# Binary experts as one written-out block, mixing steps taken in twos, halves of the signs added into halves of the columns

**Profile.** The page is one execution under the profiler, slowest core; times in us unless marked ns, Lnnn a source line. Parts: engine busy times, 40 slices in busy tenths (PEclk is TensorE's granted clock), DMA queues, the critical chain, the costliest instruction groups (busy, mean ns, idle before and its releaser), DMA issues. The chain is left out here.

```text
span 1334.0 us, 29788 instructions
## 1 busy us (share of the span) xinstructions
PE 1113.6 (83%) x11757; PEld 618.1 (46%) x11757; DVE 951.0 (71%) x2128; ACT 488.1 (37%) x943; POOL 244.7 (18%) x309
## 2 busy tenths in 40 slices
PE   4986489999999999999957899996795799678960
PEld 3321345556555555555546333332443544377750
DVE  0786468888888889898534455556245899489977
ACT  2210345455534344343414444443311144523225
POOL 0000820000010101001013000000000177777600
PEclk9998589999999999999955699998796567899995
DMA  6002210000000000000010254330102100001101
GB/s 224 12 10 75 72 44 2 2 2 3 2 3 14 7 3 2 3 2 3 13 58 10 56 107 88 75 65 19 39 17 64 13 9 10 10 9 10 8 2 33
DMA packets 54996, 40.02 MB, mean 30 GB/s; under 512 B 27459, under 2 KB 51523, under 8 KB 53844
## 3 DMA queue, kind: packets, MB, share of 16 engines
q1 hardware_dynamic: 49748, 36.57, 10.9%
q0 software_dynamic: 5120, 1.65, 1.5%
HBM read 14.67 MB, written 4.94 MB: 15 GB/s over the span
## 5 line engine op out<-in xcount | busy, mean ns | idle before, releaser
L1118 DVE CUSTOM_DVE_ANT_0 ps<-ps,arena 128x512 f32<-128x512 f32 (+3 forms) x384 | 209.0, 594 | 63.6 <-PE ps L896 62.6
L1064 ACT ACTIVATE arena<-ps 128x512 f32<-128x512 f32 (+1 forms) x320 | 160.0, 552 | 212.2 <-PE ps L921 212.1
L910 PE MATMUL ps<-arena 32*128 32x256 f32 (+3 forms) x1856 | 215.5, 352 | 2.8 <-ACT arena L1064 2.3
L896 PE MATMUL ps<-arena 32*128 32x512 f32 (+3 forms) x768 | 169.0, 536 | 9.9 <-DVE arena L1118 9.2
L910 PEld LDWEIGHTS ps<-arena 32*128 32x128 f32 (+1 forms) x1856 | 139.4, 185 | 72.5 <-issue 49.7
L1883 POOL DMA_INDIRECT arena<-node_table,arena x160 | 152.0, 950 | 55.1 <-issue 48.5
L1471 DVE TENSOR_SCALAR arena<-ps 128x704 bf16<-128x704 f32 x96 | 85.6, 891 | 79.1 <-PE ps L1414 79.1
L835 POOL TENSOR_SCALAR_AFFINE_SELECT arena<-arena 128x512 f32<-128x512 f32 (+1 forms) x72 | 41.5, 597 | 461.1 <-ACT arena L1064 414.1
L943 PE MATMUL ps<-arena 128*32 128x256 f32 (+3 forms) x1856 | 110.3, 322 | 0.9 <-POOL arena L835 0.3
L1451 ACT ACTIVATE arena<-ps 128x704 bf16<-128x704 f32 x96 | 72.2, 757 | 98.0 <-PE ps L1414 98.0
L947 PE MATMUL ps<-arena 128*32 128x256 f32 (+3 forms) x1856 | 106.0, 311 | 0.0
(11 more groups left out here) (301 smaller groups left out, 1787.7 us busy)
## 6 DMA issues: line engine op xcount, KB each, us to landing
arena<-arena SPq DMA_DIRECT2D x144, 88.0 KB, 2.2
arena<-in_L_tok_d_gamma_batched SPq DMA_DIRECT2D x4, 1024.0 KB, 9.7
arena<-node_table,arena POOLq DMA_INDIRECT x160, 2.3
arena<-xT SPq DMA_DIRECT2D x8, 264.0 KB, 4.1
xT<-in_L_ffn_edge_index SPq DMA_DIRECT2D x2, 1024.0 KB, 7.9
dT<-arena SPq DMA_DIRECT2D x12, 88.0 KB, 2.1
out_h<-h SPq DMA_DIRECT2D x3, 352.0 KB, 3.0
arena<-in_x SPq DMA_DIRECT2D x4, 256.0 KB, 8.6
```

The source lines that it names most:

```text
L896: last = pe.matmul(to[:, hd % 2, at:at + wd], qu[r, P * j:P * j + P], ku[r, lo:lo + wd], start=(at == 0), stop=True, skip_group_check=True)
L910: pe.matmul(to[0:r, hd % 2, at:at + wd], ku[d, P * j:P * j + r], qu[d, lo:lo + wd], start=(at == 0), stop=False, skip_group_check=True)
L1064: last = act.activation(to[:, x, 0:at + wd], src[:, x, 0:at + wd], ACT.Exp, scale=unit)
L1118: last = dve.tensor_tensor_reduce(tile, tile, distance[:, first:first + wd], 1.0, most if lo > 0 else -3e38, ALU.add, ALU.max, most)
```

**Timings so far.**

| what | value |
|---|---|
| median of 3 runs | 1339.36 us |
| the profiled execution | 1335.68 us, span 1334.0 us |
| TensorE busy over the span | 1113.6 us (83%) |
| VectorE, ScalarE busy over the span | 951.0 us, 488.1 us |
| L1414 mixing, x384 | 89.2 us busy, mean 317 ns |
| L1427 adding, x384 | 92.3 us busy, mean 324 ns |
| L1471 sign on VectorE, x96 | 85.6 us busy, mean 891 ns, idle before 79.1 us |
| L1451 sign on ScalarE, x96 | 72.2 us busy, mean 757 ns, idle before 98.0 us |
| L1397 loads of the stacks, x144 | 88.0 KB each, 2.2 us to landing |

**Task.**

```python
gate = sigmoid(einsum('hbi,ei->hbe', xh, proj_w) + proj_b) > 0.5     # 8 experts
w = einsum('hbe,heio->hbio', gate, weight)                          # a 64 x 64 matrix for each token
y = einsum('hbi,hbio->hbo', sign(xh), sign(w)) * scale
h = h + y
```

**Change tried.** Both blocks become one, written out without loops. The logits come in three groups of 11 tiles, eight buffers instead of two hold the gated signs, and the stacks are two buffers of two chunks each, whose loads can start while tiles are still being turned. TensorE mixes two steps and then adds two. The two products of an adding go to partitions 0 to 63 and 64 to 127 of the accumulator; at a chunk's end ScalarE copies the accumulator, TensorE joins the halves with one more product, and VectorE scales and keeps it. The 34 products of the identity stay, between the turning and the mixing.

```diff
-    NP = NG * 2
+    NAN, NS, THIRD = 8, 4, NT // 3
+    NCK, PR = N // CH, NG
+    STEPS = NCK * PR
     aT = ar.take(P, NQ * N, BF16).rearrange("p (q t) -> p q t", q=NQ)
-    an = [ar.take(P, IN * E, BF16) for _ in range(2)]
+    an = [ar.take(P, IN * E, BF16) for _ in range(NAN)]
...
-    stack = [ar.take(96, NG * CH, BF16).rearrange("p (g t) -> p g t", g=NG) for _ in range(3)]
+    stack = [ar.take(96, NG * 2 * CH, BF16).rearrange("p (g t) -> p g t", g=NG) for _ in range(2)]
...
+    total = [ar.take(P, CH, BF16) for _ in range(2)]
...
+            def load(double, lo, hi):
+                first = 2 * CH * double
+                sp.wait_ge(kept, (first + hi + P - 1) // P)
+                if double >= 2:
+                    sp.wait_ge(mixed, 2 * PR * (double - 1))
+                for s in range(3):
+                    for r in range(4):
+                        sp.dma_start(stack[double % 2].rearrange("p (q r) t -> p q r t", r=4)[32 * s:32 * s + 32, :, r, lo:hi],
+                                     aT[32 * r:32 * r + 32, :, first + lo:first + hi]).then_inc(first_stacked if hi == CH else stacked[double % 2], 16)
+            load(0, 0, CH)
+            load(0, CH, 2 * CH)
+            for double in range(1, NCK // 2):
+                load(double, 0, 2 * CH)
...
-            pe.wait_ge(loaded, 64)
-            for t in range(NT):
-                last = pe.matmul(ps[:, 0, E * t:E * t + E], xT[:, P * t:P * t + P], pw, start=True, stop=True)
-            last.then_inc(logits, 1)
-            for t in range(NT):
-                b = 1 + t % 3
+            def project(g):
+                for i in range(THIRD):
+                    t = THIRD * g + i
+                    last = pe.matmul(ps[:, LOGITS_AT[g], E * i:E * i + E], xT[:, P * t:P * t + P], pw, start=True, stop=True)
+                last.then_inc(logits, 1)
+            def turn(t):
                 pe.wait_ge(made, t + 1)
                 if t >= 3:
                     pe.wait_ge(kept, t - 2)
-                pb = ps[:, b, :].bitcast(BF16)
+                pb = ps[:, 1 + t % 3, :].bitcast(BF16)
                 for q in range(NQ):
-                    last = pe.transpose(pb[:, P * q:P * q + P], an[t % 2][:, P * q:P * q + P], identb[:])
+                    last = pe.transpose(pb[:, P * q:P * q + P], an[t % NAN][:, P * q:P * q + P], identb[:])
                 last.then_inc(turned, 1)
+            def mix(n):
+                ck, g = n // PR, n % PR
+                if n == 0:
+                    pe.wait_ge(kept, NT)
+                    pe.wait_ge(w_placed, 192)
+                if g == 0:
+                    wait_stacked(pe, ck)
+                if n >= 3:
+                    wait_signed(pe, n - 3)
+                at = CH * (ck % 2)
+                for f in range(2):
+                    last = pe.matmul(ps[:, 2 * (n % 3) + f, 0:CH], wl[:, P * (2 * g + f):P * (2 * g + f) + P],
+                                     stack[ck // 2 % 2][:, g, at:at + CH], start=True, stop=True)
+                last.then_inc(mixed, 1)
+            def add(n):
+                ck, g = n // PR, n % PR
+                if g == 0 and ck >= 2:
+                    pe.wait_ge(sum_kept, ck - 1)
+                wait_signed(pe, n)
+                for f in range(2):
+                    last = pe.matmul(ps[D * f:D * f + D, 6 + ck % 2, 0:CH], pair_sum_big if n % 2 else pair_sum, sgn[n % NS][:, f, :],
+                                     start=(g == 0), stop=(g == PR - 1))
+                last.then_inc(summed, 1)
+            def join(ck):
+                pe.wait_ge(collected, ck + 1)
+                pe.matmul(ps[0:D, 6 + ck % 2, 0:CH], pair_sum, total[ck % 2], start=True, stop=True).then_inc(whole, 1)
+            pe.wait_ge(loaded, 64)
+            project(0)
+            project(1)
+            for t in range(4):
+                turn(t)
+            project(2)
+            for t in range(4, NT):
+                turn(t)
+            stay_warm(pe, m, 0, 34)
+            for n in range(0, STEPS + 2, 2):
+                if n < STEPS:
+                    mix(n)
+                    mix(n + 1)
+                if n >= 2:
+                    add(n - 2)
+                    add(n - 1)
+                if n % PR == 6 and n > PR:
+                    join(n // PR - 1)
+            join(NCK - 1)
...
+            def collect(ck):
+                act.wait_ge(summed, PR * (ck + 1))
+                if ck >= 2:
+                    act.wait_ge(whole, ck - 1)
+                act.activation(total[ck % 2], ps[:, 6 + ck % 2, 0:CH], ACT.Copy).then_inc(collected, 1)
...
+            for n in range(0, STEPS, 2):
+                if n >= NS:
+                    act.wait_ge(summed, n - NS + 1)
+                act.wait_ge(mixed, n + 1)
+                b0 = 2 * (n % 3)
+                act.activation(sgn[n % NS], ps[:, b0:b0 + 2, 0:CH], ACT.Sign).then_inc(sign_act, 1)
+                if n % PR == 2 and n > PR:
+                    collect(n // PR - 1)
+            collect(NCK - 1)
...
+            def keep(ck):
+                dve.wait_ge(whole, ck + 1)
+                dve.tensor_scalar(dT[:, CH * ck:CH * ck + CH], ps[0:D, 6 + ck % 2, 0:CH], sc, None, ALU.mult).then_inc(sum_kept, 1)
...
-            with sp.Fori(0, NCK // Q) as k:
-                for q in range(Q):
-                    sp.wait_ge(mixed, PR * (Q * k + q) + PR)
-                    settle(sp)
-                    for s in range(3):
-                        for r in range(4):
-                            sp.dma_start(stack[q].rearrange("p (q r) t -> p q r t", r=4)[32 * s:32 * s + 32, :, r, :],
-                                         aT[32 * r:32 * r + 32, :, bass.ds((Q * k + q) * CH, CH)]).then_inc(stacked[q], 16)
...
-            pe.sem_inc(mixed, Q * PR)
-            stay_warm(pe, m, 0, 34)
-            def mix(k, m_):
-                q, n = m_ // PR, m_ % PR
-                ck = Q * k + q
-                if n == 0:
-                    pe.wait_ge(stacked[q], 192 * (k + 1))
-                wait_signed(pe, ck if n >= 3 else ck - 1, (n - 3) % PR)
-                for f in range(2):
-                    last = pe.matmul(ps[:, 2 * (m_ % 3) + f, 0:CH], wl[:, P * (2 * n + f):P * (2 * n + f) + P],
-                                     stack[q][:, n, :], start=True, stop=True)
-                last.then_inc(mixed, 1)
-            def add(k, m_):
-                q, n = m_ // PR, m_ % PR
-                ck = Q * k + q
-                if n == 0:
-                    pe.wait_ge(sum_kept, ck + (2, 0, 1)[q])
-                wait_signed(pe, ck, n)
-                settle(pe)
-                for f in range(2):
-                    last = pe.matmul(ps[0:D, sum_bank[q], 0:CH], pair_sum_big if on_dve[n] else pair_sum, sgn[m_ % NS][:, f, :],
-                                     start=(n == 0 and f == 0), stop=(n == PR - 1 and f == 1))
-                last.then_inc(summed, 1)
-            with pe.Fori(0, NCK // Q) as k:
-                mix(k, 0)
-                mix(k, 1)
-                for m_ in range(Q * PR):
-                    if m_ + 2 < Q * PR:
-                        mix(k, m_ + 2)
-                    add(k, m_)
...
+            for n in range(1, STEPS, 2):
+                if n >= NS:
+                    dve.wait_ge(summed, n - NS + 1)
+                dve.wait_ge(mixed, n + 1)
+                b0 = 2 * (n % 3)
+                dve.tensor_scalar(sgn[n % NS], ps[:, b0:b0 + 2, 0:CH], TINY, -TINY, ALU.min, ALU.max).then_inc(sign_dve, 1)
+                if n % PR == 7 and n > PR:
+                    keep(n // PR - 1)
+            keep(NCK - 1)
 def retention(m):
```

More of the change, by code:

```diff
@@ L1265, in binary_experts @@
     wl = ar.take(96, NG * 2 * P, BF16)
-    NS = 4
     sgn = [ar.take(P, 2 * CH, BF16).rearrange("p (n t) -> p n t", n=2) for _ in range(NS)]
+    total = [ar.take(P, CH, BF16) for _ in range(2)]
     pair_sum, pair_sum_big = ar.take(P, D, BF16), ar.take(P, D, BF16)
@@ L1271, in binary_experts @@
     sc = ar.take(D, 1)
-    loaded, w_in, wstep, w_placed, zeroed = sem("c_loaded"), sem("c_w_in"), sem("c_wstep"), sem("c_w_placed"), sem("c_zeroed")
+    loaded, w_in, wstep, w_placed = sem("c_loaded"), sem("c_w_in"), sem("c_wstep"), sem("c_w_placed")
     logits, gates, signs, made, turned, kept = (sem("c_" + s) for s in ("logits", "gates", "signs", "made", "turned", "kept"))
+    stacked, first_stacked, mixed = [sem(f"c_stacked_{i}") for i in range(2)], sem("c_first_stacked"), sem("c_mixed")
+    sign_act, sign_dve, summed, collected, whole, sum_kept = (
+        sem("c_" + s) for s in ("sign_act", "sign_dve", "summed", "collected", "whole", "sum_kept"))
     sg3 = sg.rearrange("p (k d) -> p k d", d=D)
@@ L1276, in binary_experts @@
     wl4 = wl.rearrange("p (g f i o) -> p g f i o", g=NG, f=2, i=2)
+    LOGITS_AT = (6, 7, 5)
     def loads(sp):
@@ L1292, in binary_experts, with wait_stacked, wait_signed @@
     norm(m, 1, loads, ones_row)
+    def wait_stacked(eng, ck):
+        if ck == 0:
```

(80 more changed lines are left out.)

**After the run.** Faster: a run takes 4.8% less time than it did.

The kernel after takes 1273.83 us (median of 10 runs, 1270.3 to 1285.14), the kernel before in the same rounds 1339.15 us; the ratio is 0.9523, with a 95% interval of 0.949 to 0.9557. It is faster, by 65 us. The profiled execution took 1282.81 us with a span of 1281.0 us, so it lies near the long end of those runs.

What follows compares the result with a forecast made beforehand. The prediction took TensorE to bound the mixing, at 0.56 us a step after the change. From 1339.4 us it subtracted 51 us in the mixing and 7 us ahead of it: 1281 us, range 1267 to 1298 us.

Steps and rivals of the forecast that it cites:

- TensorE set the pace of the mixing, not the loop: Mixing: TensorE takes 0.82 us a step; VectorE and ScalarE need only 0.89 and 0.76 us per two steps and wait.
- The halves run side by side: Adding: the two products into column halves run together, so two steps cost six product times, 0.90 us, plus turns.
- way to a loss: Mixing: halves one after the other and late stack loads keep 0.82 us a step, 1341 us; chance of slower 0.02.
- Steps in twos save half of the turns between mixing and adding: Mixing: two steps pay two turns of about 0.11 us each, 0.22 us, within 1.12 us per two steps.
- The joins between chunks: Mixing, chunk ends: these joins hide mostly; the longer end of copy, join and keep adds about 2 us once.
- About 7 us ahead of the mixing: Before mixing: earlier turning, block boundary and wait for the stack save 7 us in all.
- The identity products: Between turning and mixing: the forecast left them unchanged, with no saving.
- The turning: Before mixing: gates start after a third of the logits; turning goes by ScalarE's copies, 0.61 us a tile, ending 5 us earlier.
- VectorE was simply quicker: Turning, follow-up rival: with two buffers a tile keeps about 0.5 us and mixing starts at most 1.5 us later.
- The boundary and the wait: Before mixing: the block boundary and the 1.8 us wait for the stack go, part of the 7 us.
- The loads of the doubled stacks fit: Mixing: loads of doubled stacks have some 18 us per 2.2 MB and should fit, at 120 GB/s.

**Why the prediction was right, and where its sizes were off.**

**TensorE set the pace of the mixing, not the loop: right.** The forecast split a mixing step of 0.82 us into four products of 0.15 us and two turns of 0.11 us. The kernel before with its loops written out, registers and nops gone, kept the 0.82 us and took 1335.04 us, a ratio of 0.9999 (0.997 to 1.0027).

**The halves run side by side: right.** The forecast took this from another stage, where four half-width products took 1.01 us and two of full width 1.06 us from start to start. With both products of an adding back in one accumulator, two steps took 1.42 us instead of 1.12 us, the mixing 24.9 us more, and the kernel 1300.86 us instead of 1273.83 us. The Trainium skill, "TensorEngine Tiling (Array Packing)", section Key Properties, says that different tiles of the array can load weights and multiply in parallel; this trace agrees, with four adding products and the change back to mixing in 0.42 us instead of 0.71 us. The forecast's way to a loss, halves one after the other and late loads, for 1341 us, did not come: with the halves one after the other the kernel still gained 38 us.

**Steps in twos save half of the turns between mixing and adding: right.** With steps mixed and added one by one, two took 1.35 us instead of 1.12 us and the mixing 21.3 us more; the forecast's 0.22 us a pair makes 21 us. The forecast had read the 0.11 us from the rows without a cause. The cause is the change between a stationary of 128 columns and one of 64: with the adding widened to 128 columns and both products in one accumulator, the gaps vanished, two steps took 1.19 us instead of 1.42 us, and the kernel 1280.81 us instead of 1300.86 us. The same page and section of the Trainium skill says that changing the tiling mode, not just the tile, drains TensorE; this case puts 0.11 to 0.12 us on each change.

**The main cause of the measured gain** is these two together: TensorE's stream of two steps fell from 1.64 us to 1.12 us, and the mixing from 160.7 us to 112.2 us, 48.5 us of the 60.1 us that the stage gave. Halves (24.9 us) and twos (21.3 us), each measured by undoing it alone, account for 46.2 us of the 48.5 us. The forecast had 51 us: the pace was exact, and the joins at the chunks' ends with the slow start and the long last end cost 112.2 - 107.5 = 4.7 us and not 2 us. The joins between chunks, which the forecast let hide mostly, show at eleven places: two steps last 1.27 us there instead of 1.12 us, 1.7 us in all.

**About 7 us ahead of the mixing: the direction right, the size too small.** It was 11.6 us. The forecast had 5 us from the turning of the tiles, 2 us from the block boundary and the wait for the first stack, and nothing from the 34 identity products.

- *The identity products* are the term that was put at nothing: 7.33 us instead of 9.5 us, 2.2 us. They ran wholly at the upper level of the clock (1.00), since TensorE's granted clock had risen during the turning (0.81 over it, 0.50 before). With two buffers of gated signs and nothing else changed, the clock stayed at 0.50 through the turning and the products took 9.5 us.
- *The turning* came to its last tile 6.2 us earlier, counted from the first logits (742.74 - 712.32 = 30.4 us instead of 748.20 - 711.59 = 36.6 us). That it goes by ScalarE's copies was right but for the last two tiles, which waited for VectorE; the mis-sized term is the time of a copy. The forecast took half of a row of two copies, 1.22 us. There the second copy had to wait for its tile, which TensorE could turn only when VectorE had made it, 0.61 us after the first. The kernel before, at the last tiles:

```profile
746.80 0.34 PEld L1333 LDWEIGHTS ps<-identb,arena 128*128 128x128 bf16 x4 [0.44 <-DVE arena L1356]
747.41 0.35 PEld L1333 LDWEIGHTS ps<-identb,arena 128*128 128x128 bf16 x4 [0.27 <-DVE arena L1356]
...
748.20 0.61 PE L1333 MATMUL ps<-identb,arena 128*128 128x128 bf16 x4 [0.17 <-DVE arena L1356]
```

  With tiles in store ScalarE starts a copy every 0.49 us, although each lasts 0.59 us or more, so they overlap. Over 29 tiles the difference is an estimated 3.5 us. The clock has no part in it, as the tiles took 0.49 us each at the lower level (nine tiles in 4.41 us at 0.54) and at the upper (fourteen in 6.86 us at 1.00). The store of eight buffers has: with two, a tile took 0.70 us and mixing started 8.4 us later, 6.2 us of it from the tiles and 2.2 us from the identity products. So the rival falls that VectorE was simply quicker: its products took 0.69 us each with two buffers and with eight, and the thirds of the logits were the same. Some of the gain was lost again, as TensorE waited 1.92 us for VectorE ahead of the last third of the logits.
- *The boundary and the wait* gave 3.3 us and not 2 us: the wait of 1.8 us for the stack went, and from the start of the last tile to the first identity product 0.24 us passed instead of 1.69 us.

The Trainium skill, "TensorE: Matmul & The Clock Gate", section What's actually happening, describes a clock set by how busy the engine has recently been. This trace agrees in part: 0.50 while gaps of 0.18 us recur in the turning, and a rise to 1.00 in a turning without them; but 0.50 also held through most of the logits, in which TensorE shows no gap. What in the turning raised it, beyond the missing gaps, is open.

**The loads of the doubled stacks fit: right.** From the first mixing to the last, TensorE's waits show no load; in the mixing it was busy 110.5 of 112.2 us while the DMA engines moved 99 GB/s.

**The sum: 1281 us against 1273.83 us, inside the range of 1267 to 1298 us.** The stage gave 60.1 us, 2 us more than forecast; that this is so close is partly luck, as 2.5 us less than forecast in the mixing and 4.6 us more ahead of it partly cancel. The medians differ by 65.3 us, and the other 5 us no profile shows: of the two profiled executions, before and after, the one after had the longer rest. The part of the program behind the stage, the same in all kernels, took between 406 and 420 us:

| kernel | behind the stage, us | the profiled span, us |
|---|---|---|
| before | 412.1 | 1334.0 |
| after | 418.5 | 1281.0 |
| both halves into one accumulator | 406.6 | 1295.1 |
| steps mixed and added one by one | 420.3 | 1304.1 |
| before, written out | 406.3 | 1328.6 |
| two buffers of gated signs | 416.4 | 1282.1 |
| both halves into one accumulator, adding widened to 128 columns | 411.0 | 1279.2 |

The part ahead of the stage varies as well: its end lay between 707.1 and 713.5 us of the span. The granted clock goes with the length of the rest: the first 267 us behind the stage had 0.81 in the two shortest, and the kernel after needed 279 us for the same instructions, at 0.78 in the first half and 0.76 in the second. Executions of the kernel after at a mean clock of 0.898 or 0.899 took 1270.3 to 1274.33 us, those at 0.889 to 0.894 took 1277.1 to 1285.14 us. That the clock differs is shown; what decides in a run which way it goes is open, and several us of each comparison of medians hang on it: steps taken one by one cost 33 us by the medians, but 21.3 us in the mixing and some 23 us between executions of like clock.

**What to carry to other kernels.**

Where TensorE sets the pace, read the starts of groups of products: what is more than columns times the pace of one is a gap, and a gap at each change between a 64-column and a 128-column stationary (0.11 to 0.12 us here) is made rarer by grouping the steps, or taken out by making the stationaries equally wide, even at the price of unused columns. Two products of 64 columns into the two halves of the partitions cost one product's time here (four of them and a change 0.42 us, against 0.71 us into one half), so it paid to use both halves and to join them once a chunk. Before the duration of an instruction is taken as its engine's pace, look whether the next one was there to be started: a copy by ScalarE alone lasted 0.60 us, but the copies followed one another every 0.49 us once tiles were in store. And a store that keeps TensorE free of gaps can earn more than its own wait: here the work behind the turning ran 2.2 us faster at the upper level of the clock.

**What was not expected of the hardware.**

- Widening every adding product to 128 columns, half of them useless, took 20.4 us off the mixing (137.1 to 116.7 us). It comes within 4.5 us of the mixing with side-by-side halves, which pays two changes of width a pair.
- VectorE stood still while GpSimd filled a tile (POOL is GpSimd): the same small operation (128x64, bf16) took 0.17 us before and 3.51 us after, where it starts 0.04 us behind GpSimd's fill of 3.51 us. Gating with signs took 12.75 / 11 = 1.16 us a tile over the first eleven (1.81 us over the five that ran beside GpSimd's work) and 6.71 / 11 = 0.61 us over the next eleven without it, and GpSimd's subtraction 2.44 us instead of 2.12 us. The Trainium skill, "SBUF — State Buffer", section Who interferes with whom, says that one shared pair of ports is an exclusive lock between the two; this trace agrees. It cost little here, as TensorE was at its logits for most of that time, but not nothing: TensorE waited 1.92 us for the fourth tile.

The fill and the small operation in the kernel after, then the small operation before:

```profile
712.28 3.51 POOL L1335 MEMSET arena<- 96x4096 bf16 x1 [18.70 <-POOLq L489]
...
712.32 3.51 DVE L1448 TENSOR_SCALAR arena<-arena 128x64 bf16<-128x64 bf16 x1 [6.07 <-PEq L489]
...
724.94 0.17 DVE L1350 TENSOR_SCALAR arena<-arena 128x64 bf16<-128x64 bf16 x1
```
